# Moving the copies of fetched probability tiles on ScalarE and VectorE in an attention kernel

## The edit

In `body`, ACT takes the two exponentials of a pair one directly after the other. The high part of tile 2p-6 (tile 0 at p = 3) moves from between the exponentials of the iteration before to behind `copy_s125(b, p - 1)`, and the high part of tile 2 moves behind the last `copy_s125`. DVE's low parts follow, and in every iteration `e12` now stands before `transpose_blocks(b, 2 * p - 3)`. In the first image, the high parts of tiles 5 and 6 stand a few value tiles later, and on DVE the moments of the next image mostly follow the value tiles.

```diff
 ScalarE, first
                 split_v(0, 0)
-                split_pt(0, 5)
                 split_v(0, 1)
                 split_v(0, 2)
-                split_pt(0, 6)
+                split_pt(0, 5)
                 split_v(0, 3)
                 split_v(0, 4)
                 split_v(0, 5)
+                split_pt(0, 6)
                 split_v(0, 6)
 ScalarE, body
                 for p in range(1, PAIRS):
                     if p >= 2:
                         copy_s125(b, p - 1)
+                        if p >= 3:
+                            split_pt(b, 2 * p - 6)
                         copy_s1(b, p)
                     if p >= 3:
                         split_pt(b, 2 * p - 5)
                     copy_s12(b, p)
                     exponent(b, 2 * p - 2)
-                    if p >= 2:
-                        split_pt(b, 2 * p - 4)
                     exponent(b, 2 * p - 1)
                 copy_s125(b, PAIRS - 1)
+                split_pt(b, 2)
                 split_v(b, 0)
 VectorE, first
                 split_pt(0, 4)
-                transpose_blocks(0, 7)
-                split_pt(0, 5)
                 split_v(0, 1)
                 split_v(0, 2)
+                transpose_blocks(0, 7)
+                split_v(0, 3)
+                split_pt(0, 5)
+                split_v(0, 4)
                 moments(1, 0)
+                split_v(0, 5)
                 split_pt(0, 6)
-                split_v(0, 3)
-                moments(1, 1)
-                split_v(0, 4)
-                moments(1, 2)
-                split_v(0, 5)
                 split_v(0, 6)
                 split_v(0, 7)
+                for k in range(1, KC):
+                    moments(1, k)
                 split_pt(0, 7)
-                moments(1, 3)
                 group_stats(1)
 VectorE, body
                 for p in range(1, PAIRS):
                     e22(b, p - 1)
+                    if p >= 3:
+                        split_pt(b, 2 * p - 6)
                     e11(b, p)
+                    e12(b, p - 1)
                     if p >= 2:
                         transpose_blocks(b, 2 * p - 3)
-                    e12(b, p - 1)
                     if p >= 3:
                         split_pt(b, 2 * p - 5)
                     e21(b, p - 1)
                     inverse(b, 2 * p - 2)
                     transpose_blocks(b, 2 * p - 2)
-                    if p >= 2:
-                        split_pt(b, 2 * p - 4)
                     inverse(b, 2 * p - 1)
                 e22(b, PAIRS - 1)
+                split_pt(b, 2)
                 transpose_blocks(b, 5)
```

## The computation

```python
xn = group_norm(x, gn_gamma, gn_beta)                       # 32 groups, eps 1e-6
q = conv1x1(xn, wq, bq).reshape(B, C, H * W)                # (16, 512, 1024), float32
k = conv1x1(xn, wk, bk).reshape(B, C, H * W)
v = conv1x1(xn, wv, bv).reshape(B, C, H * W)
energy = jnp.einsum('bci,bcj->bij', q, k) * C ** (-0.5)
attn = jax.nn.softmax(energy, axis=-1)
out = jnp.einsum('bij,bcj->bci', attn, v).reshape(B, C, H, W)
return conv1x1(out, wp, bp) + x
```

## The kernel as it stood

| | before |
|---|---|
| time, median of 3 runs | 2023.41 us (2022.96 to 2025.39) |
| the profiled execution's own time | 2018.04 us |
| its span in the trace | 2015.8 us |
| PE matmul busy | 2005.4 us (99%) |
| PE weight load busy | 1641.9 us (81%) |
| DVE busy | 1598.8 us (79%) |
| ACT busy | 783.8 us (39%) |
| DMA, mean | 152 GB/s |
| granted TensorE clock | 1.00 of full speed |

### Profiler output for the unedited kernel

One profiled execution on the slowest core, in us unless ns is written; L12 is line 12 of the kernel. 1 busy time (PEld: TensorE's weight loads), 2 busy tenths in 40 slices (PEclk: granted clock), 3 DMA queues, 4 the chain that ended last, 5 costly groups with the idle time before them and its releaser, 6 DMA issues.

```text
span 2015.8 us, 26834 instructions
## 1 busy us (share of the span) xinstructions
PE 2005.4 (99%) x8750; PEld 1641.9 (81%) x8750; DVE 1598.8 (79%) x2834; ACT 783.8 (39%) x1201; POOL 20.8 (1%) x41
## 2 busy tenths in 40 slices
PE   9999999999999999999999999999999999999999
PEld 5888888888888888888888888888888888888887
DVE  7787888878888788787877888788887888878872
ACT  3234425344352443524334253443534334244340
POOL 0000000000000000000000000000000000000000
PEclk9999999999999999999999999999999999999999
DMA  4552634436254463534625445263443625446252
GB/s 167 171 185 105 216 119 143 169 116 221 101 169 144 138 215 121 154 131 152 207 109 173 141 144 186 104 217 116 149 163 120 222 96 173 139 143 216 79 156 95
DMA packets 182600, 306.57 MB, mean 152 GB/s; under 512 B 16688, under 2 KB 147760, under 8 KB 174384
## 3 DMA queue, kind: packets, MB, share of 16 engines
q1 hardware_dynamic: 181184, 303.12, 45.4%
q10 hardware_dynamic: 1392, 3.15, 0.4%
HBM read 201.34 MB, written 104.86 MB: 152 GB/s over the span
## 4 chain that ended last, share of the span: by engine, by line
PE 82%; DMA 9%; SPq 3%; DVE 3%; issue 1%; ACT 1%; DVEq 0%; ACTq 0%
PE ps L425 27%; PE ps L427 27%; PE ps L426 27%; DMA scratch<-blocks_out 6%; DMA blocks_in<-scratch 2%; SPq L314 2%; DVE blocks_out L1133 1%; ACT prob L754 1%; DMA w_pt<-wp_t 1%; PE ps L680 1%; DVE prob L1126 1%; DVE ps L1108 1%; SPq L322 0%; ACT s_buf L747 0%; DVE row_inv L1124 0%
## 5 line engine op out<-in xcount | busy, mean ns | idle before, releaser
L426 PE MATMUL ps<-up_lo,tv_hi 128*128 128x512 f32 x1024 | 398.3, 389 | 0.0
L425 PE MATMUL ps<-up_hi,tv_hi 128*128 128x512 f32 x1024 | 398.3, 389 | 0.0
L427 PE MATMUL ps<-up_hi,tv_lo 128*128 128x512 f32 x1024 | 398.3, 389 | 0.0
L764 ACT ACTIVATE up_hi<-blocks_in 128x1024 fp32r<-128x1024 f32 x128 | 135.9, 1061 | 303.0 <-DMA blocks_in<-scratch 303.0
L427 PEld LDWEIGHTS ps<-up_hi,tv_lo 128*128 128x128 f32 x1024 | 192.2, 188 | 39.9
L425 PEld LDWEIGHTS ps<-up_hi,tv_hi 128*128 128x128 f32 x1024 | 192.2, 188 | 39.9
L426 PEld LDWEIGHTS ps<-up_lo,tv_hi 128*128 128x128 f32 x1024 | 192.2, 188 | 39.8
L784 ACT ACTIVATE tv_hi<-x_in 128x512 fp32r<-128x512 f32 x120 | 75.4, 633 | 321.9 <-DVE x_in L952 197.7
L425 PE MATMUL ps<-ms_hi,x_hi 128*128 128x512 f32 x512 | 199.3, 389 | 0.0
L426 PE MATMUL ps<-ms_lo,x_hi 128*128 128x512 f32 x512 | 199.2, 389 | 0.0
L427 PE MATMUL ps<-ms_hi,x_lo 128*128 128x512 f32 x512 | 199.2, 389 | 0.0
(11 more groups left out here) (161 smaller groups left out, 3354.4 us busy)
## 6 DMA issues: line engine op xcount, KB each, us to landing
scratch<-blocks_out SPq DMA_DIRECT2D x512, 128.0 KB, 3.5
blocks_in<-scratch SPq DMA_DIRECT2D x128, 512.0 KB, 3.8
x_in<-x SPq DMA_DIRECT2D x62, 512.0 KB, 5.4
res<-x SPq DMA_DIRECT2D x64, 256.0 KB, 3.9
blocks_in<-x SPq DMA_DIRECT2D x64, 256.0 KB, 3.6
out<-res SPq DMA_DIRECT2D x64, 256.0 KB, 2.6
out<-blocks_in SPq DMA_DIRECT2D x64, 256.0 KB, 2.5
ms_hi<-sum_parts SPq DMA_DIRECT2D x15, 1024.0 KB, 5.7
```

The lines of the kernel that those rows point to most:

```text
L425: nc.tensor.matmul(acc, left_hi, right_hi, start=start, stop=False, skip_group_check=adds)
L426: nc.tensor.matmul(acc, left_hi, right_lo, start=False, stop=False, skip_group_check=adds)
L427: return nc.tensor.matmul(acc, left_lo, right_hi, start=False, stop=stop, skip_group_check=adds)
L764: nc.scalar.activation(pt_tile(up_hi, n), fetched(n), ACT.Copy).then_inc(s_pthi, 1)
```

## On the chip

The changed kernel takes 2007.99 us (median of 6 runs, 2007.45 to 2008.61); beside it the kernel before took 2023.47 us (6 runs, 2022.24 to 2025.39).

The account below looks back on a forecast made before the run. The prediction took PE to bound the kernel, so only its gaps could be won: 15 x 0.48 = 7 us at the last pair's p3, a gain of 0.35%, to 2016.3 us, with a range of 2012.5 to 2021.

Parts of the forecast that it names:

- e12: DVE's row maximum, a step of the kernel; ahead of the transpose, forecast to delay later fetches by about 1 us.
- Where the loss sits: At the last pair's p3, PE waits for copy_s125, held on ACT by tile 2's fetch; the loss goes whole.
- The size per image: At the last pair's p3, PE loses about 0.38 + 0.10 = 0.48 us per image, 15 x 0.48 = 7 us.
- The base: Time of the kernel before from which the forecast gain was subtracted: 2023.4 us, the median of other executions.
- The side effects: e12 ahead of the transpose delays a spill and all later fetches by about 1 us, moving nothing on PE's path.
- The rival of the forecast: PE waits for another copy, as before plus 0.3 us per image, near 2028 us; slower by over 0.2%: chance 0.06.

## Looking back

### Why the prediction was right in its mechanism and wrong in its size

**The main cause.** In 15 of the 16 images PE runs a product, p3 of the last pair of query tiles, that needs `copy_s125`, ScalarE's copy of a running sum out of PSUM. In the kernel before, ScalarE's high part of fetched tile 2 (a tile of probabilities that went to DRAM and is read back) stood between the last two exponentials ahead of that copy and sat there until the fetch landed. The second exponential, the copy and p3 queued up behind it. With this one tile's high part moved behind the copy, its low part on DVE likewise, and nothing else changed, the kernel took 2008.2 us against 2020.3 us; with it alone put back into the changed kernel, 2024.0 us. That is the whole gain and no more. A copy of the same 1.06 us in the same place that waits for no fetch left the changed kernel at 2008.5 us: the wait cost, not the work.

**Where the loss sits: right.** The forecast said that PE bounds the kernel and that its one recurring wait, for the last `copy_s125`, can be won whole. After the change PE waits for no copy; the copy is ready 1.8 us before PE asks, where "over 1 us to spare" was forecast. Perfetto Trace Analysis in the Trainium skill, section Optimization Strategy, tells to look for the gaps on the most contended engine and to follow the semaphore that ends them; the trace agrees, since that one gap held the gain. The same section says that a gap which comes back regularly can mean too few buffers; here it went with every buffer left as it was, so the measurement puts it down to the order of ScalarE's list.

**The size per image: too small.** The forecast took the loss of one image, 0.48 us, times 15, which gave 7 us. By the distances from image to image that trace lost 0.61 us per image on average, or 9.1 us in 15 images; the image that was read was below the mean, and images lost between 0.13 and 0.91 us ahead of p3 alone. The 9.1 us lie within the forecast's bounds, 4.2 us of matmul idle time and 10.8 us of weight-load idle time. In four traces (three of the kernel before, one of the changed kernel with tile 2 put back) the loss was 4 to 5 us above the matmul idle time of this wait and 1.6 to 2.0 us below its weight-load idle time. Matmul idle time could not show it, since a stalled matmul is shown stretched and hides about 0.16 us of its delay under the one before: from before to after, PE's idle time fell by 5.4 us (10.4 to 5.0) and its busy time by 4.7 us (2005.4 to 2000.7). Perfetto Trace Analysis in the Trainium skill, section Identifying the Most-Contended Engine, says that matmul busy time judges badly how much room PE has, and the trace agrees: it showed PE 99% busy, 10.4 us short of the span, while the span fell by 10.1 us and still had 5.0 us of PE idle in it. Of these 10.1 us, 0.9 us lie ahead of the first of the 15 waits: at the start of the kernel PE waited 0.8 us for a weight matrix in the one execution and not in the other. They do not belong to the change, since a second trace of the kernel before has no such wait and reaches the first `copy_s125` at 192.2 us, the changed kernel at 192.3 us.

**The base: wrong, and this was avoidable.** This step cost the most: the loss was read from one execution, which took 2018.04 us, and subtracted from the median of others, 2023.4 us. That is 5.4 us of the 8.3 us by which the forecast of 2016.3 us missed; the size per image is 2.1 us, and the wait for weights 0.8 us. Subtracted from its own execution, the 9.1 us give 2008.9 us, and 2007.99 us was measured; even the forecast's 7 us would have given 2011 us, below the range. All kernels without the wait took medians of 2008.0 to 2008.5 us in every comparison, while the kernel before took 2023.5, 2020.3 and 2019.5 us beside them. In the four traces that have the wait, it is what varies from execution to execution, above a floor of 2008 us.

**The side effects: harmless as said, one size off.** `e12`, DVE's row maximum, ahead of the transpose was forecast to delay a spill and all later fetches by about 1 us without harm. With it the transpose of tile 1 ended 1.65 us later and its spill was issued 0.94 us later, but tile 2 landed only 0.35 us later (26.96 to 27.31 us after the first `copy_s125` of the image). With tile 2 put back that delay cost 3.8 us against the kernel before; in the changed kernel it cost nothing: without the new order of `e12` and of the first image it took 2008.2 us. The rival of the forecast, a wait for another copy, did not come: PE had no gap at any other copy.

**What stays open.** Why the fetch of tile 2 lands later in some images and executions than in others stays open, but the traces show where the spread arises. In three traces of the kernel before, the transposes of tiles 1 and 2 ended 12.24 to 12.25 us and 17.72 to 17.73 us after the first `copy_s125` in every image, while tile 2 landed 26.46 to 27.34 us after it. Between these stand only DMA steps, which SP issues one behind the other: the spill of tile 1, its fetch, the spill of tile 2, its fetch. The executions of 2022 to 2025 us that the forecast started from have no trace. In the four traces with the wait the time was 2008 us plus 15 times the mean start of the tile 2 copy after the first `copy_s125` of its image less 26.2 us, within 1 us. By that, their tile 2 copies would have started 26.2 + 15.5 / 15 = 27.2 us after it on average; this is an estimate from those traces, and not shown. A rival for a part of it is the clock: where the kernel before took 2020.3 us, 2 of its 19 executions took 2023.05 and 2023.60 us, and these two alone had a mean granted clock of 0.999 instead of 1.000, which while PE works would be worth about 2 us (an estimate, 0.1% of 2020 us). In all eight traces the granted clock stays at 1.00 up to PE's last matmul and falls to its lower level (0.50) only behind it, so that the 0.999 may also come from the idle end. No clock is known of the executions of 2022 to 2025 us.

### What to carry to other kernels

On an engine that runs its list in order, a step that waits for a DMA belongs behind every step that the bounding engine waits for, as far as its own result is not needed sooner, even if the list is mostly idle: a busy share of 39% on ScalarE hid a wait that cost 11 to 15.5 us, while an extra 1.06 us of work per image in the same place cost nothing. Size such a wait over all its repetitions and by the distances between starts on the bounding engine, and subtract it from the time of the execution that was traced. If the timed executions lie apart from the traced one, a part of the time hangs on something that varies; where that is the wait itself, as in the four traces here, removing the dependence gains that part as well.

### What was not expected of the hardware

The fetch's landing passed straight through to the time: over 14 distances in each of three traces of the kernel before, an image took 122.5 us plus the start of its tile 2 copy (0.02 us behind the landing) less 26.2 us, within 0.06 us, while that start spread over 0.9 us (26.49 to 27.36 us). With the dependence gone, the 14 distances of the changed kernel's trace are 122.51 or 122.52 us.
